# Triangle update on eight cores: the last stage with five PSUM banks for its outputs, one for the gate sums, one for the turned update and one for the small numbers of the normalisation

### What is the reference?

```
a = x @ Wa + ba
b = x @ Wb + bb
g = sigmoid(x @ Wg + bg)
u[i,k,c] = sum over j of a[j,i,c] * b[j,k,c]
y = x + (g * u) @ Wo + bo
out = (y - mean(y)) * rsqrt(var(y) + 1e-5) * gamma + beta     # over c
```

### Which lines change?

The finish divides the eight banks in another way: bank 0 for `small`, bank 1 for gate sums, bank 2 for turned u, banks 3 to 7 for outputs. `small` thereby moves from SBUF to PSUM. Gate sums and turned u have one buffer each where they had two, so `gate_product(s)` now waits for `sigmoid(s-1)` and `turn(s)` for `gating(s-1)`; `residual(s)` waits for `normalise(s-5)`. In PE's list `turn(s+2)` moves from between `residual(s)` and `output(s)` to behind `gate_product(s+2)`.

```diff
-BANKS = 4
+BANKS = 5
...
-        self.small = at("small", small + 2 * BATCH_TILES * 6 * 4, [P, 2, 6, BATCH_TILES])
...
-        self.ps_g = low_banks[:, 0:2, :]
-        self.ps_t = low_banks[:, 2:4, :]
-        self.ps_o = high_banks[:, :, :].rearrange("p b (t c) -> p b t c", t=TILES)
+        self.small = banks[:, 0, 0:12 * BATCH_TILES].rearrange("p (s n i) -> p s n i", s=2, n=6)
+        self.ps_g = banks[:, 1, :]
+        self.ps_t = banks[:, 2, :]
+        self.ps_o = banks[:, 3:8, :].rearrange("p b (t c) -> p b t c", t=TILES)
...
-                if step >= 2:
-                    pe.wait_ge(gates, step - 1)
-                nc.tensor.matmul(c.ps_g[:, step % 2, :], c.w_g[:, :], c.x_t[slot][:, sub, :],
+                if step >= 1:
+                    pe.wait_ge(gates, step)
+                nc.tensor.matmul(c.ps_g, c.w_g[:, :], c.x_t[slot][:, sub, :],
                                  start=True, stop=True).then_inc(gate_sums, 1)
...
-                if step >= 2:
-                    pe.wait_ge(gateds, step - 1)
+                if step >= 1:
+                    pe.wait_ge(gateds, step)
...
             for step in range(STEPS):
                 residual(step)
-                if step + AHEAD < STEPS:
-                    turn(step + AHEAD)
                 output(step)
                 if step + AHEAD < STEPS:
                     gate_product(step + AHEAD)
+                    turn(step + AHEAD)
```

More of the change, by code:

```diff
@@ L261, in __init__ @@
         self.stats = at("stats", small, [P, 2, BATCH_TILES, 6])
-        self.small = at("small", small + 2 * BATCH_TILES * 6 * 4, [P, 2, 6, BATCH_TILES])
[L263 to L272, removed]
-        self.ps_g = low_banks[:, 0:2, :]
-        self.ps_t = low_banks[:, 2:4, :]
-        self.ps_o = high_banks[:, :, :].rearrange("p b (t c) -> p b t c", t=TILES)
+        self.scale = at("scale", small + 2 * BATCH_TILES * 6 * 4, [P, 2, 3, BATCH_TILES])
+        self.factor = at("factor", small + 3 * BATCH_TILES * 6 * 4, [P, 2, BATCH_TILES])
+        self.shift = at("shift", small + 3 * BATCH_TILES * 6 * 4 + 2 * BATCH_TILES * 4, [P, 2, BATCH_TILES])
+        banks = ctx.enter_context(nc.psum_tensor("banks", [P, 8, N], F32))
+        self.ps_ab = banks[:, 0:4, :].rearrange("p (s h) (i c) -> p s (h i) c", h=2, c=P)
+        self.ps_early = banks[:, 4:8, :].rearrange("p b (n k) -> p b n k", n=2)
+        self.ps_u = [banks[:, first:first + 4, :].rearrange("p b (n k) -> p (b n) k", n=2) for first in (0, 4)]
+        self.small = banks[:, 0, 0:12 * BATCH_TILES].rearrange("p (s n i) -> p s n i", s=2, n=6)
+        self.ps_g = banks[:, 1, :]
+        self.ps_t = banks[:, 2, :]
+        self.ps_o = banks[:, 3:8, :].rearrange("p b (t c) -> p b t c", t=TILES)
 def build(nc, x_cols, x_tokens, Wa, ba, Wb, bb, Wg, bg, Wo, bo, gamma, beta, out):
@@ L500, in gate_product @@
                     pe.wait_ge(x_in[slot], 16 * (step // SUBS // CHUNK_SLOTS + 1))
-                if step >= 2:
-                    pe.wait_ge(gates, step - 1)
-                nc.tensor.matmul(c.ps_g[:, step % 2, :], c.w_g[:, :], c.x_t[slot][:, sub, :],
+                if step >= 1:
+                    pe.wait_ge(gates, step)
+                nc.tensor.matmul(c.ps_g, c.w_g[:, :], c.x_t[slot][:, sub, :],
                                  start=True, stop=True).then_inc(gate_sums, 1)
             def turn(step):
-                if step >= 2:
-                    pe.wait_ge(gateds, step - 1)
+                if step >= 1:
+                    pe.wait_ge(gateds, step)
                 for t in range(TILES):
-                    last = nc.tensor.matmul(c.ps_t[:, step % 2, t * P:(t + 1) * P], c.u_all[:, :, step * TILES + t],
+                    last = nc.tensor.matmul(c.ps_t[:, t * P:(t + 1) * P], c.u_all[:, :, step * TILES + t],
                                             c.ident[:, :], is_transpose=True, start=t == 0, stop=True,
@@ L587, in sigmoid @@
                     act.wait_ge(gateds, step - 1)
-                nc.scalar.activation(c.gate[step % 2][:, :], c.ps_g[:, step % 2, :], ACT.Sigmoid,
+                nc.scalar.activation(c.gate[step % 2][:, :], c.ps_g, ACT.Sigmoid,
                                      bias=c.bias_g[:, 0:1]).then_inc(gates, 1)
@@ L691, in gating @@
                     dve.wait_ge(outputs, step - GATED_SLOTS + 1)
-                nc.vector.tensor_tensor(c.gated[step % GATED_SLOTS][:, :], c.ps_t[:, step % 2, :],
+                nc.vector.tensor_tensor(c.gated[step % GATED_SLOTS][:, :], c.ps_t,
                                         c.gate[step % 2][:, :], ALU.mult).then_inc(gateds, 1)
```

### Where does the old version spend its time?

The page is one execution under the profiler, slowest core; times in us unless marked ns, Lnnn a source line. Parts: engine busy times, 40 slices in busy tenths (PEclk is TensorE's granted clock), DMA queues, the critical chain, the costliest instruction groups (busy, mean ns, idle before and its releaser), DMA issues.

```text
span 1235.5 us, 14065 instructions; the slowest of 8 cores (1212.5 to 1235.5 us)
## 1 busy us (share of the span) xinstructions
PE 987.5 (80%) x5456; PEld 854.2 (69%) x5456; DVE 548.3 (44%) x1516; ACT 220.1 (18%) x572; POOL 255.1 (21%) x227
## 2 busy tenths in 40 slices
PE   6678799987978698989998898777776677776774
PEld 6678789987878688988988887544444444444443
DVE  3445695558744496557100000433333333333335
ACT  0000340005100150000000001222223222223223
POOL 0000480008200291000000000133333333333333
PEclk9888788898987678779999999877777777677776
DMA  8999849997799957999999999122222222122001
GB/s 243 305 279 283 269 152 291 290 300 240 239 240 264 303 177 222 289 291 267 331 337 342 341 341 326 36 69 69 68 69 68 69 68 68 69 71 100 35 34 68
DMA packets 85896, 244.71 MB, mean 198 GB/s; under 512 B 3523, under 2 KB 65990, under 8 KB 66502
## 3 DMA queue, kind: packets, MB, share of 16 engines
q1 hardware_dynamic: 84816, 243.41, 63.2%
q10 hardware_dynamic: 1014, 0.40, 0.2%
HBM read 164.10 MB, written 79.69 MB: 197 GB/s over the span
## 4 chain that ended last, share of the span: by engine, by line
PE 49%; DMA 27%; DVE 12%; ACT 8%; issue 3%; SPq 0%; ACTq 0%; DVEq 0%
DMA ab_scratch<-stage 17%; PE low_banks L469 15%; PE high_banks L534 9%; DMA ring<-ab_scratch 9%; ACT o_t L602 7%; PE low_banks L504 6%; PE high_banks L524 4%; PE low_banks L512 4%; DVE low L168 3%; PE high_banks L492 3%; PE high_banks L529 2%; PE low_banks L492 2%; DVE resident L626 2%; DVE stage L626 2%; DVE u_all L210 2%
## 5 line engine op out<-in xcount | busy, mean ns | idle before, releaser
L469 PE MATMUL low_banks<-w_ab,x_piece 128*128 128x128 f32 x3072 | 411.8, 304 | 64.8 <-DVE stage L636 29.1
L469 PEld LDWEIGHTS low_banks<-w_ab,x_piece 128*128 128x128 f32 x3072 | 405.9, 219 | 68.7 <-issue 68.7
L626 DVE TENSOR_TENSOR resident<-low_banks,bias_ab 128x384 f32<-128x384 f32 x192 | 106.6, 555 | 208.4 <-PE low_banks L469 130.9
L856 POOL TENSOR_TENSOR o_t<-o_t,gamma_b 128x1024 f32<-128x1024 f32 x30 | 71.2, 2372 | 609.5 <-ACT o_t L602 609.5
L168 POOL TENSOR_TENSOR low<-resident,high 128x320 fp32r<-128x320 f32 (+2 forms) x160 | 112.8, 741 | 354.4 <-ACT high L162 354.4
L698 DVE BATCH_NORM_STATS2 stats<-high_banks 128x6 f32<-128x128 f32 x256 | 71.5, 291 | 248.9 <-PE high_banks L534 248.9
L524 PEld LDWEIGHTS high_banks<-ident,x_t 128*128 128x128 f32 x256 | 32.3, 160 | 198.6 <-ACT o_t L602 197.0
L524 PE MATMUL high_banks<-ident,x_t 128*128 128x128 f32 x256 | 50.8, 331 | 128.8 <-ACT o_t L602 128.8
L162 ACT ACTIVATE high<-resident 128x320 fp32r<-128x320 f32 (+1 forms) x240 | 73.3, 383 | 384.2 <-DVE stage L626 332.2
L534 PEld LDWEIGHTS high_banks<-w_o,gated 128*128 128x128 f32 x512 | 106.2, 307 | 24.7 <-issue 24.7
L534 PE MATMUL high_banks<-w_o,gated 128*128 128x128 f32 x512 | 122.8, 416 | 0.0
(11 more groups left out here) (48 smaller groups left out, 699.2 us busy)
## 6 DMA issues: line engine op xcount, KB each, us to landing
x_piece<-in_x_cols SPq DMA_DIRECT2D x80, 1024.0 KB, 9.8
ab_scratch<-stage SPq DMA_DIRECT2D x48, 1280.0 KB, 12.5
ring<-ab_scratch SPq DMA_DIRECT2D x40, 1536.0 KB, 19.1
x_t<-in_x_tokens SPq DMA_DIRECT2D x16, 1024.0 KB, 6.6
out_dram<-o_t SPq DMA_DIRECT2D x15, 1024.0 KB, 8.0
out_dram<-o_t SPq DMA_DIRECT2D x4, 256.0 KB, 2.0
bias_ab<-in_L_conv_ba ACTq DMA_DIRECT2D x1, 64.0 KB, 3.3
w_ab<-in_L_conv_Wa SPq DMA_DIRECT2D x1, 64.0 KB, 2.4
```

The costliest lines, as they stand in the source:

```text
L469: last = nc.tensor.matmul(c.ps_ab[:, step % PSUM_SLOTS, i, :], c.x_piece[:, piece % X_SLOTS, part * STEP_COLS + i, :], c.w_ab[:, P:2 * P] ...
L626: return nc.vector.tensor_tensor(out, products_of, bias, ALU.add)
L856: nc.gpsimd.tensor_tensor(tiles, tiles, by_row(c.gamma_b, rows), ALU.mult).then_inc(scaled, 1)
```

### How fast was the old version?

| | us |
|---|---|
| median of three runs | 1252.72 |
| the three runs | 1235.84, 1252.72, 1253.03 |
| the profiled execution, device time | 1237.32 |
| its span, slowest core (core 7) | 1235.5 |
| spans of the eight cores | 1212.5 to 1235.5 |

### What did the forecast say?

It took PE and ACT waiting for each other, 7.38 us a step, as the finish's bound; 777.1 + 61 x 3.29 + 5.0 + 11.7 = 994.5 us, plus 1.8 = 996. Within 996 to 1012 it said 1004, range 990 to 1051.

### What happened to the run time?

Change in run time: -19.2%.

The changed kernel takes 997.86 us (median of four runs, 986.97 to 1001.26), the kernel before beside it 1244.28. The ratio is 0.8079, 95% interval 0.7966 to 0.8192: a fifth less. The forecast was 1004, in a range from 990 to 1051. Medians here are of all runs; ratios leave out those in which one die was disturbed. The profiled execution took 999.5 us, 997.7 of them the span of its slowest core, here core 1.

The account below looks back on a forecast made before the run.

Parts of the forecast that it names:

- The loop: Finish: PE and ACT wait for each other once a step, 2.2 of 7.38 us; the fifth bank removes the wait.
- The step: Finish: with the wait gone, PE's own work at 2.4 GHz sets the step, 3.29 us, for 61 steps.
- Single banks cost nothing: Finish: one bank each for gate sums and turned u adds no steady-state wait on PE; slack 1.7 us each.
- The start: Start of the finish: gate_product(1) waits for sigmoid(0); first output ends at 777.1 instead of 774.99, cost 2.1 us.
- The end: From the last output's end to the span's end: 11.7 us instead of 12.6, as line 720's stall goes.
- small in PSUM: DVE's small operations: +8 ns each; stalls beside POOL should vanish, -0.46 us per two steps; nothing reaches PE.
- Rival B: Dense finish gets a granted clock of 0.81: step 3.93 us, 1036 us or 1051 with the band; chance 0.27.
- F: Rival: single buffers make PE wait through sigmoid and gating each step, 4.77 us a step, 1087 us; chance 0.06.
- C: Rival: PE's clock stays at 1.2 GHz in the finish, 6.58 us a step, 1200 us; chance 0.05.
- D: Rival: the change doesn't open the PE-ACT loop, step stays 7.38 us, 1239 us, no change; chance 0.03.
- E: Rival: small in PSUM makes DVE the bound, about 1310 us at 0.6 us more per small operation; chance 0.01.
- The band of 15 us: Whole kernel: the new median may lie anywhere from 996 to 1012 us, as the old was 15.4 above its profiled execution.

Follow-up runs that it names:

- e1: Changed kernel with four output banks instead of five, all else as changed; 1164.28 us.
- e2: Changed kernel with five output banks and NORM_LAG 5 instead of 4; 1156.72 us.
- e5: Changed kernel with four output banks and two more products a step on PE, whose result nothing reads; 1114.02 us.
- e3: Changed kernel with turn(s+2) put back between residual and output; 1088.43 us.
- e7: Changed kernel with small back in SBUF and POOL's two operations over one tile in each half chunk instead of eight; 1001.10 us.
- e4: Changed kernel with small back in SBUF, five output banks kept; 1064.71 us.
- e10: Early gates, second run: changed kernel with first two gate products before the second stage's last two parts, first two sigmoids before ACT's last u copy; 1002.42 us.
- e8: Early gates, first run, on another chip: changed kernel with its first two gate products and sigmoids moved ahead into the second stage's end; 1008.76 us.
- e9: Changed kernel run again unaltered, on one chip with the second early-gates run; 1012.15 us, ratio to before 0.8061.
- e6: Kernel before with NORM_LAG 3 instead of 4, still four output banks; 1142.37 us.

### Why was the prediction right, and where its sizes were off?

The finish of the changed kernel's profiled core, from its first gate product at 771.26 to the end at 997.7, is 226.4 us. The sum had 994.5 - 768.7 = 225.8. That the two agree to 0.6 us is luck: the start was put 2.55 us too short, the 61 steps 2.4 us too long, and the two cancel. Its terms:

- **The loop** (2.2 us of waiting a step, closed by residual(s+1), normalise(s-3), sigmoid(s+2), gate_product(s+2)): right. The wait is gone in the changed kernel and is back with either number (e1, e2). That such a wait costs the clock too is shown by e5, for the loop of e1.
- **The step, 3.29 us**: measured 3.25; 61 steps are 198.3 us instead of 200.7.
- **Single banks cost nothing, because turn is last**: right in the changed kernel, where PE has no wait at 502 or 511 in the steady state. What the text left out is how much depends on the move of turn: e3 puts it at 1.4 us a step.
- **The start, 8.4 us from first gate product to first output**: measured 10.95. The order was as worked out; the durations were taken at 2.4 GHz, but PE had been idle and ran at 1.2: product 1.64 instead of 1.02, the two turns 1.06 and 1.15 instead of 0.7 each, outputs 1.85 instead of 1.16.
- **The last two steps, 5.0**: 5.1. **The end, 11.7**: from 985.61 to 997.7, 12.1. That line 720 would not be held there any more was right.
- **small in PSUM**: +8 ns an operation was right for line 761 (157 ns against 149 in e7). The evidence that PSUM operands escape the holds was not what the text took it for: in the trace of before no gating between 800 and 1220 us overlaps an operation of POOL, so its 692 ns said nothing about that; the changed kernel shows it. And the worth of the move was mis-sized. The text had the holds by POOL at 0.46 us per two steps, the median of line 763 before, and nothing of it on PE. That median belongs to a kernel in which POOL is idle two thirds of the time. In the dense finish there are two holds a batch, up to 2.1 and 2.3 us long, and they reach PE: e4, 1.04 us a step, some 66 us in all. This did not hurt the forecast because the change moves small in the same stroke.
- **Rival B, a granted clock of 0.81**: it did not come in the profile of the changed kernel, where all eight cores had 1.00 in the finish. It did come with early gates, on two cores of e10's slowest execution, so it was no idle rival, but no profile of the changed kernel shows it. Its price was put at 3.93 us a step by the count of records in the projection; measured there 3.78. Not all of a step goes with the clock: from 1.00 to 0.81 a record of the gate product went from 594 to 698 ns, x 1.18, one of the output products from 275 to 308, x 1.12. The Trainium skill (TensorE: Matmul & The Clock Gate, Seeing it yourself) ties this level, 13/16, to a third core of a die with dense matmuls. By that rule the traces differ: with PE busy throughout on all eight cores the clock was 1.00 on all of them in the profiles of the changed kernel, e7, e8 and e9, and 0.81 on two of them in that of e10.
- **F, C, D and E** did not come. Their marks are absent: no PE wait at 502, 511 or 523, no steady clock of 0.5, DVE with 14 us idle in 50. One sign was missed by a little: ACT's sigmoid was to wait less than 1.2 us a step, and waited 75.4 / 61 = 1.24 on average.
- **The band of 15 us** for the median was not needed: 997.86 lies 1.6 below the profiled 999.5. In e9 the same kernel had a median of 1012.15, at the band's upper end.

### What carries over to other kernels?

When two engines wait for each other once a step, write down the loop with its step numbers: what opens it is a distance (buffers minus lag), and often one number of it can be changed without a new buffer. Price every wait on PE twice, once as time and once for the clock that PE gets behind it. And price a stall from the profile for the density that the changed kernel will have, not for the old one: what an idle neighbour hides, a busy one will charge.

### What did the runs show of the hardware that was not expected?

- With 37.6 us of 50 busy and a wait of 1.1 us in each 4.65 us step, PE kept 1.00 from 800 to 1070 us (e3). With 35 to 37 of 50 busy and waits of 1.6 us it had stretches of 10 us at 1.00, with steps of 5.1 us, and others at 0.67 to 0.83 (e1). Added work that nobody reads brought it back to 1.00 and made the kernel 50 us faster (e5).
- A clock of 0.81 with which a core entered the dense finish stayed for all of it (e10, cores 2 and 3, over 230 us). Other cores that had 0.81 in the second stage, at 700 to 710 us, had 1.00 in the finish (core 4 of e5, core 6 of e7, cores 6 and 7 of e8).
- A 128 x 8 operation of DVE that takes 0.15 us was held 2.29 us, a whole operation of POOL. In SBUF only some lines of the chain were held (761 and 767 in e4, 720 and 725 in e6), those that happened to be due while POOL worked. 720 and 725 have a single input, in SBUF, and write to SBUF.
